# VectorE order around four attention groups: statistics, residual sum, value bias, weight peaks and unit factors at other levels, and the last weight product and magnitudes one group earlier

### Which function is being tuned?

```python
def step(state, qkvg):                                  # gated attention, S = 128
    qt, kt, vt, gt = qkvg
    state = gt[:, :, None] * state + kt[:, :, None] * vt[:, None, :]
    return state, jnp.einsum('bs,bst->bt', qt, state)
...
y = ln(x) + out @ Wo + bo
x = x + layernorm(y) * gamma + beta
...
def fp4_quant_dequant(x):                               # also of gate, up and down weights
    xb = x.reshape(shape[:-1] + (shape[-1] // 16, 16))
    scale = jnp.maximum(jnp.max(jnp.abs(xb), axis=-1, keepdims=True) / 6.0, 1e-12)
    idx = jnp.searchsorted(_MID, jnp.abs(xb / scale))
    return (_GRID[idx] * jnp.sign(xb) * scale).reshape(shape)
```

### What does the change do?

The order of several pieces of work is altered; every piece stays.

- Step 2: the reduction of the weight peaks moves from the end of step 1 to behind level 0. The copy of the unit factors goes on its own, behind level 1; the other ten small unit instructions go behind the statistics of y, ahead of level 4.
- Step 2: the statistics of group 3 move from ahead of level 4 to behind level 2.
- All steps: the sum x + y goes from ahead of level 2 to ahead of level 3.
- Step 1: the first values' bias goes from behind level 1 to behind level 2, and TensorE makes the last of the value tiles behind level 2.
- GpSimd's product for the third weight matrix is made in step 2 instead of step 3 (the addition of beta to group 1 takes its place in step 3), and ScalarE takes its magnitudes in step 3 ahead of the copy of normT instead of behind q.

```diff
--- before.py
+++ after.py
@@ -164,12 +164,14 @@
 
     LIFTED = 12
 
+    def units_on_vector(self, dve):
+        dve.wait_ge(self.unit_spread, 1)
+        self.nc.vector.tensor_copy(self.unit[:], self.unit_ps).then_inc(self.lift_ready, 1)
+
     def lifts_on_vector(self, dve):
 
         nc, unit, inv_unit, units, products, ready = self.nc, self.unit, self.inv_unit, self.units, self.products, self.lift_ready
         IB, XB = self.inter // QBLOCK, self.hidden // QBLOCK
-        dve.wait_ge(self.unit_spread, 1)
-        nc.vector.tensor_copy(unit[:], self.unit_ps).then_inc(ready, 1)
         nc.vector.memset(self.floors[:, IB:IB + XB], X_LIFT * SCALE_FLOOR).then_inc(ready, 1)
         nc.vector.memset(units[:, 3:4], -0.5).then_inc(ready, 1)
         nc.vector.memset(units[:, 4:5], LN_EPS * X_LIFT ** -2).then_inc(ready, 1)
@@ -412,8 +414,8 @@
     rounds = len(quantizer.rounds)
 
 
-    MULTIPLY_STEP, MAGNITUDE_STEP, ROUND_STEP = [0, 1, 3], [1, 2, 3], [1, 2, 3]
-    BETA_STEP = [1, 2, 4, 4]
+    MULTIPLY_STEP, MAGNITUDE_STEP, ROUND_STEP = [0, 1, 2], [1, 2, 3], [1, 2, 3]
+    BETA_STEP = [1, 3, 4, 4]
     MIDDLE = 4
 
     def rounds_at(k, place):
@@ -658,10 +660,12 @@
                 level(n, r, 1, 0)
                 level(n, r, 1, 1)
             if k == 1:
-                v_product(range(T // 2, T), 0, True)
+                v_product((T - 2,), 0, False)
             if k == 2:
                 quantizer.powers_on_tensor(pe)
             for i in range(2, 8):
+                if k == 1 and i == 3:
+                    v_product((T - 1,), 0, True)
                 if k >= 1 and a and i in (3, 4):
                     transposes(k, p, i - 3)
                 for half in range(HALVES):
@@ -759,6 +763,8 @@
                     act.wait_ge(y_done, k - 2)
                 nc.scalar.activation(outT, out_ps, ACT.Identity).then_inc(outT_ready, 1)
             if live(k, groups):
+                if k == MAGNITUDE_STEP[-1]:
+                    quantizer.magnitude_on_scalar(act, len(MAGNITUDE_STEP) - 1)
                 for c in range(DC):
                     act.wait_ge(normT_done, DC * k + c + 1)
                     if c == 0 and k >= 1:
@@ -770,7 +776,7 @@
                 if k >= 2:
                     act.wait_ge(out_done, k - 1)
                 nc.scalar.activation(qk[:, p, 0], proj_ps[:, 2], ACT.Identity, bias=b_qkg[:, 0:1]).then_inc(q_ready, 1)
-                if k in MAGNITUDE_STEP:
+                if k in MAGNITUDE_STEP[:-1]:
                     quantizer.magnitude_on_scalar(act, MAGNITUDE_STEP.index(k))
                 act.wait_ge(k_done, k + 1)
                 nc.scalar.activation(qk[:, p, 1], proj_ps[:, 0], ACT.Identity, bias=b_qkg[:, 1:2]).then_inc(k_ready, 1)
@@ -862,37 +868,7 @@
                     quantizer.round_on_vector(dve, ROUND_STEP.index(k), part)
                 low_parts(part)
 
-            decays(0)
-            decays(1)
-            if k == 1:
-                dve.wait_ge(bv_in, 16)
-                values(0, 0)
-            if k == 2:
-                quantizer.lifts_on_vector(dve)
-            if 0 in parts and live(k - 3, groups):
-                dve.wait_ge(scaled_ready, k - 2)
-                dve.wait_ge(beta_ready, k - 2)
-                xk = x_res[:, bass.ds((k - 3) * T, T), :]
-                nc.vector.tensor_tensor(xk, y[:], xk, ALU.add).then_inc(x1_ready, 1)
-            decays(2)
-            decays(3)
-            if c:
-
-                if k >= 3:
-                    dve.wait_ge(x1_ready, k - 2)
-                dve.wait_ge(y_done, k - 1)
-                dve.wait_ge(bo_ready, k - 1)
-                nc.vector.tensor_tensor(y[:], y_ps[:].rearrange("p b (t d) -> p (b t) d", d=D), residual[:, p],
-                                        ALU.add).then_inc(y_ready, 1)
-                dve.wait_ge(y_ready, k - 1)
-                for t in range(T):
-                    last = nc.vector.bn_stats(ybn[:, t], y[:, t])
-                last.then_inc(ybn_ready, 1)
-                dve.wait_ge(ybn_ready, k - 1)
-                for t in range(T):
-                    last = nc.vector.bn_aggr(y_mv[:, t], ybn[:, t])
-                last.then_inc(y_stats, 1)
-            if ahead:
+            def next_statistics():
                 if k == -1:
                     dve.wait_ge(x_first, 16)
                 else:
@@ -909,6 +885,45 @@
                 for t in range(T):
                     last = nc.vector.bn_aggr(x_mv[:, 1 - p, t], bn[:, t])
                 last.then_inc(x_stats, 1)
+
+            decays(0)
+            if k == 2:
+                quantizer.powers_on_vector(dve)
+            decays(1)
+            if k == 2:
+                quantizer.units_on_vector(dve)
+            decays(2)
+            if k == 1:
+                dve.wait_ge(bv_in, 16)
+                values(0, 0)
+            if k == 2:
+                next_statistics()
+            if 0 in parts and live(k - 3, groups):
+                dve.wait_ge(scaled_ready, k - 2)
+                dve.wait_ge(beta_ready, k - 2)
+                xk = x_res[:, bass.ds((k - 3) * T, T), :]
+                nc.vector.tensor_tensor(xk, y[:], xk, ALU.add).then_inc(x1_ready, 1)
+            decays(3)
+            if c:
+
+                if k >= 3:
+                    dve.wait_ge(x1_ready, k - 2)
+                dve.wait_ge(y_done, k - 1)
+                dve.wait_ge(bo_ready, k - 1)
+                nc.vector.tensor_tensor(y[:], y_ps[:].rearrange("p b (t d) -> p (b t) d", d=D), residual[:, p],
+                                        ALU.add).then_inc(y_ready, 1)
+                dve.wait_ge(y_ready, k - 1)
+                for t in range(T):
+                    last = nc.vector.bn_stats(ybn[:, t], y[:, t])
+                last.then_inc(ybn_ready, 1)
+                dve.wait_ge(ybn_ready, k - 1)
+                for t in range(T):
+                    last = nc.vector.bn_aggr(y_mv[:, t], ybn[:, t])
+                last.then_inc(y_stats, 1)
+            if ahead and k != 2:
+                next_statistics()
+            if k == 2:
+                quantizer.lifts_on_vector(dve)
             if k == 1:
                 quantizer.scales_on_vector(dve, 2)
                 quantizer.peaks_on_vector(dve)
@@ -963,8 +978,6 @@
                         last = nc.vector.scalar_tensor_tensor(leaving, state[:, r * T + t], tot[7][:, t:t + 1], update,
                                                               ALU.mult, ALU.add)
                     last.then_inc(state_ready, 1)
-            if k == 1:
-                quantizer.powers_on_vector(dve)
 
         return step
```

More of the change, by code:

```diff
@@ L863, in round_part @@
                 low_parts(part)
+            def next_statistics():
+                if k == -1:
+                    dve.wait_ge(x_first, 16)
+                else:
+                    dve.wait_ge(x_loaded[1 - p], 8 * (k + 1 - (1 - p)) + 16)
+                if k >= 0:
+                    dve.wait_ge(x_stats, k + 1)
+                if k >= 1:
+                    dve.wait_ge(x_shift_ready, k)
+                for t in range(T):
+                    if k == -1 and t == T // 2:
+                        dve.wait_ge(x_loaded[0], 16)
+                    nc.vector.bn_stats(bn[:, t], tile(k + 1, t)).then_inc(bn_ready, 1)
+                dve.wait_ge(bn_ready, T * (k + 2))
+                for t in range(T):
+                    last = nc.vector.bn_aggr(x_mv[:, 1 - p, t], bn[:, t])
+                last.then_inc(x_stats, 1)
             decays(0)
+            if k == 2:
+                quantizer.powers_on_vector(dve)
             decays(1)
+            if k == 2:
+                quantizer.units_on_vector(dve)
+            decays(2)
             if k == 1:
@@ L894, in step @@
                 last.then_inc(y_stats, 1)
-            if ahead:
[L896 to L903, removed]
-                for t in range(T):
[L905 to L908, removed]
-                for t in range(T):
-                    last = nc.vector.bn_aggr(x_mv[:, 1 - p, t], bn[:, t])
-                last.then_inc(x_stats, 1)
+            if ahead and k != 2:
+                next_statistics()
+            if k == 2:
+                quantizer.lifts_on_vector(dve)
             if k == 1:
```

### What did one profiled run look like?

One profiled execution on the slowest core, in us unless ns is written; L12 is line 12 of the kernel. 1 busy time (PEld: TensorE's weight loads), 2 busy tenths in 40 slices (PEclk: granted clock), 3 DMA queues, 4 the chain that ended last, 5 costly groups with the idle time before them and its releaser, 6 DMA issues. The chain is left out here.

```text
span 414.4 us, 9196 instructions; the slowest of 8 cores (406.3 to 414.4 us)
## 1 busy us (share of the span) xinstructions
PE 380.8 (92%) x3314; PEld 268.1 (65%) x3314; DVE 344.0 (83%) x676; ACT 246.6 (59%) x587; POOL 198.8 (48%) x308
## 2 busy tenths in 40 slices
PE   6788798997887899999999999989999899999996
PEld 5354565755666466677777777867766556666675
DVE  1689779889867998998888968984798999999992
ACT  3513524454268766576679647868759666765453
POOL 3530435324426666476456532474534455755440
PEclk9978768888888888899999999999999999999999
DMA  7760000000000006122122421130013232424311
GB/s 202 151 196 0 2 2 3 2 2 2 2 2 0 2 3 75 38 53 63 40 41 59 58 40 38 40 78 1 2 40 40 72 71 65 101 65 90 71 46 51
DMA packets 51791, 19.74 MB, mean 48 GB/s; under 512 B 47761, under 2 KB 50594, under 8 KB 51746
## 3 DMA queue, kind: packets, MB, share of 16 engines
q1 hardware_dynamic: 51458, 18.96, 21.6%
q10 hardware_dynamic: 288, 0.20, 0.2%
HBM read 5.64 MB, written 2.10 MB: 19 GB/s over the span
## 5 line engine op out<-in xcount | busy, mean ns | idle before, releaser
L1282 POOL TENSOR_TENSOR f_t<-f_t,f_inverse 128x256 f32<-128x256 f32 (+1 forms) x64 | 69.4, 1100 | 57.0 <-DVE f_inverse L1793 57.0
L1335 PE MATMUL banks<-gateT,f_xT 128*128 128x192 f16 (+1 forms) x384 | 67.3, 322 | 2.5 <-ACT f_xT L1496 1.6
L1335 PE MATMUL banks<-upT,f_xT 128*128 128x512 f16 (+1 forms) x384 | 64.8, 321 | 0.0
L1335 PEld LDWEIGHTS banks<-gateT,f_xT 128*128 128x128 f16 x384 | 33.8, 99 | 32.0 <-ACT f_xT L1496 11.0
L1742 DVE SCALAR_TENSOR_TENSOR f_total<-f_magic,f_t 128x960 f32<-128x960 f32 (+2 forms) x38 | 39.2, 1032 | 16.9 <-ACT f_magic L1504 16.2
L1335 PEld LDWEIGHTS banks<-upT,f_xT 128*128 128x128 f16 x384 | 35.1, 100 | 16.0 <-issue 3.7
L1717 DVE TENSOR_REDUCE f_scale<-f_t 128x60 f32<-128x960 f32 (+2 forms) x38 | 37.7, 993 | 5.2 <-ACT f_t L1541 2.6
L1529 ACT ACTIVATE f_silu<-banks,units 128x704 f32<-128x704 f32 x32 | 27.1, 847 | 23.7 <-PE banks L1335 23.0
L1496 ACT ACTIVATE f_xT<-banks 128x512 f16<-128x512 f16 x32 | 18.9, 592 | 36.8 <-PE banks L1329 36.7
L1756 DVE SCALAR_TENSOR_TENSOR f_on_grid<-f_magic,f_total 128x960 f16<-128x960 f32 (+2 forms) x38 | 38.8, 1021 | 0.6
L1504 ACT ACTIVATE f_magic<-f_t 128x256 f32<-128x256 f32 (+1 forms) x64 | 35.5, 594 | 4.7 <-POOL f_t L1282 2.9
(11 more groups left out here) (201 smaller groups left out, 828.6 us busy)
## 6 DMA issues: line engine op xcount, KB each, us to landing
out<-x_res SPq DMA_DIRECT2D x8, 256.0 KB, 2.4
x_res<-L_attn_a_x SPq DMA_DIRECT2D x3, 512.0 KB, 18.0
w_rows<-ffn_rows SPq DMA_DIRECT2D x1, 768.0 KB, 11.6
w_rows<-ffn_rows SPq DMA_DIRECT2D x1, 704.0 KB, 19.4
w_rows<-ffn_rows SPq DMA_DIRECT2D x1, 640.0 KB, 15.9
first_weights_sb<-first_weights SPq DMA_DIRECT2D x1, 578.0 KB, 7.9
x_res<-L_attn_a_x SPq DMA_DIRECT2D x2, 256.0 KB, 2.8
f_hT<-f_parts SPq DMA_TRANSPOSE x30, 2.8
```

The source lines that it names most:

```text
L1282: nc.gpsimd.tensor_tensor(t, t, broadcast(inverse[:, blocks].unsqueeze(2), [P, blocks.stop - blocks.start, QBLOCK]), ALU.mult).then_inc(t_ ...
L1335: last = nc.tensor.matmul(out[:, first:end], xT[:, n % 2, c], w[:, side, wc, first:end], start=j == 0, stop=j == len(passes) - 1)
```

### What were the times without the change?

| What | Value |
|---|---|
| median of three runs | 415.21 us |
| profiled execution | 416.21 us, span of its slowest core 414.4 us |
| spans of the eight cores | 406.3 to 414.4 us |
| granted TensorE clock, profiled core | 0.73 in 48 to 74 us, 0.81 in 74 to 98 us, 0.97 in 125 to 414 us |
| 20 to 28 us: TensorE / VectorE busy | 5.26 / 6.45 us of 8 |
| 28 to 48 us (rest of step 1) | 15.90 / 18.71 us of 20 |
| 48 to 74 us (step 2) | 23.59 / 21.25 us of 26 |
| 74 to 98 us (step 3) | 21.96 / 20.38 us of 24 |
| 98 to 125 us (step 4) | 23.22 / 21.51 us of 27 |
| 125 to 414 us | 276.33 / 247.38 us of 289 |

### Did it help?

Run time went down by 0.6%.

The changed kernel took 412.74 us (median of 22 runs), the kernel before 415.38 us (22 runs) beside it: ratio 0.994, 95% interval 0.9919 to 0.9961. It is faster by 2.6 us, or 0.6%. In some executions the cores of a die run at a lower clock and the time is some per cent longer; these are left out of every ratio and interval, so a ratio can differ from that of the two medians beside it.

What follows compares the result with a forecast made beforehand. It took steps 1 to 3 as bound by whichever of VectorE and TensorE is last, with only idle time to gain: 0.9 + 0.1 + 0.2 = 1.2 us off, predicting 413.8 us, range 412.0 to 415.6.

Steps and rivals of the forecast that it cites:

- the peaks kept TensorE waiting 0.91 us, and that wait goes: Step 2: the peaks ahead of level 0 kept TensorE waiting 0.91 us for level 1; moved, level 1 starts about 0.9 us earlier.
- the wait is worth the 0.9 us it lasts: Step 2: TensorE runs without a gap from level 1 to level 7, so the 0.9 us gained stays.
- TensorE's unbroken list allows only 0.9 us at level 7: Step 2: VectorE reaches level 4 some 1.5 us sooner, but TensorE's gapless work lets only 0.9 us through at level 7.
- in step 3 TensorE bounds level 7, so the magnitudes give 0 to 0.3 us: Step 3: VectorE's 1.30 us wait for the magnitudes goes, but it then waits for TensorE at level 7; gain 0 to 0.3 us.
- cores with a higher clock gain more, up to 2.5 us: Steps 1 to 3: cores with a higher clock are more VectorE-bound and gain up to 2.5 us.
- the sum: Whole kernel: 0.9 us from step 2, 0.1 from step 1 and 0.2 from step 3 make 1.2 us off.
- step 1 gives nearly nothing: Step 1: the value bias no longer waits 1.21 us, but level 3 still hangs on TensorE; gain 0.1 us.
- carried unchanged to the end: After steps 1 to 3: the 1.2 us gain stays the same to the kernel's end.
- the way to slower, where the sum x + y makes VectorE late for level 3 and the fuller stretch gets a lower clock: Steps 3 and 4: the 1.2 us sum delays level 3 and TensorE's clock drops, ending at 417 us; slower by over 0.5%: 0.07.

### Why was the prediction right in direction and too small in size?

**The main cause.** The change gains because it takes away a 0.91 us wait of TensorE, which held TensorE at half its clock, or was followed by a fall to it, in the part that runs the second group through its eight levels of products (step 2). TensorE waited there, ahead of level 1, for VectorE, which first reduced the three weight peaks with two tiny instructions and only then did its part of level 0.

- Moving only these two instructions behind VectorE's part of level 0 took the kernel to 0.995 of before (0.9911 to 0.9988).
- Filling the same wait with five idle products, with nothing moved, took it to 0.9948 (0.9912 to 0.9984).
- Undoing only the part with the peaks and unit factors in the changed kernel left no gain (1.0044, 0.9992 to 1.0097).
- The full change is at 0.994 (0.9919 to 0.9961).

The spans of single cores say the same with less noise. The median core took 411.3 us before, 408.5 with the peaks' reduction moved alone, 408.6 with the idle products, 407.75 with the full change and 411.0 with the peaks and unit factors put back. So the wait gives about 2.8 of the 3.6 us. Of the cores that had no lower clock all along, with the wait in place 4 of 12 had a stretch of about 14 us at half clock, and 2 others fell to half clock within some 1 us of its end; in the six profiles without the wait, or with it filled, none of 46 cores did either.

The Trainium skill, in TensorE: Matmul & The Clock Gate, "HAM oscillation — how this bites in real kernels", tells of waits between groups of matmuls that put TensorE back to its half rate, so that the next group starts at it. Its waits are for transfers and last 3 to 5 us. The trace agrees in direction, with a much shorter wait: with five idle products in the 0.91 us wait, step 2 went from 27.1 to 24.8 and 24.9 us.

**Step: the peaks kept TensorE waiting 0.91 us, and that wait goes.** Right, and it was the right place to look. On cores at full clock 0.30 us of it stays.

**Step: the wait is worth the 0.9 us it lasts.** This is the term that was mis-sized. Step 2 shrank by 3.3 us (27.14 to 23.82 us, median of the cores). Moving the peaks alone gave 3.5 us there by the median and 2.7 us by the mean (26.77 to 24.08 us). At full clock the same move is worth only 0.6 us (24.18 to 23.56 us), so by the means some 2.1 us of it are clock. That the time still fell inside the stated range is partly luck: this term was too small, and part of what it left out was lost again in the later layers (below).

**Step: TensorE's unbroken list allows only 0.9 us at level 7.** Wrong. I took the list's length in the trace of one core, which had a clock of 0.73 in that stretch, as a property of the work. The same products are shorter at full clock, and then VectorE bounds the step: TensorE waits for it at level 5, for 0.81 us already in the kernel before (core 6), and for 0.47 us in the changed one (core 0). The line before, then after:

```profile
58.09 0.33 PE L555 MATMUL banks<-qk 128*32 128x32 f32 x16 [0.81 <-DVE total L836]
```
```profile
58.66 0.33 PE L557 MATMUL banks<-qk 128*32 128x32 f32 x16 [0.47 <-DVE total L842]
```

At full clock the statistics in their new place are worth 1.3 us (24.45 us with them put back, 23.11 with them moved). Most of that pays for the unit instructions (eleven besides the copy, 1.1 us in all), which now stand ahead of level 4: with the peaks' reduction moved alone step 2 takes 23.55 us at full clock, so all other moves of the change together give 0.4 us there.

**Step: in step 3 TensorE bounds level 7, so the magnitudes give 0 to 0.3 us.** Wrong for the same reason. With the third weight product and the magnitudes put back, step 3 took 22.9 us at full clock and 22.0 with them early: 0.86 us. TensorE's limit was seen at a clock of 0.81.

**Step: cores with a higher clock gain more, up to 2.5 us.** Wrong, it is the other way round. In step 2 the cores at full clock gained 1.1 us (24.18 to 23.11), those with a granted clock of 0.86 or 0.87 some 2.5 us (26.9 to 24.4), and the two at 0.76, which took 28.2 and 28.3 us, have no counterpart any more.

**Step: the sum.** The terms add up to 1.2 us off 415.2, which is 414.0; the forecast of 413.8 lies 0.2 us lower without a term of its own.

**Step: step 1 gives nearly nothing.** Right. From VectorE's level 0 to its masked product behind level 7, step 1 took 20.56 us before and 20.70 after, medians of the cores.

**Step: carried unchanged to the end.** Wrong. The feed-forward and state-space layers took 283.75 us before and 285.10 after by the median. Five of the eight cores lose 1.7 us in one place near 275 us, where TensorE falls to half clock after a 1.24 us wait for a transfer; cores 0, 5 and 7 pass the same wait at full clock. The two kinds of core after the change, first core 4, then core 0:

```profile
273.16 2.63 PE L1398 MATMUL banks<-downT,w_magic 128*128 128x256 f16 x12 [1.24 <-DMA w_magic<-f_parts]
```
```profile
270.45 1.48 PE L1398 MATMUL banks<-downT,w_magic 128*128 128x256 f16 x12 [1.24 <-DMA w_magic<-f_parts]
```

The twelve products take 2.63 or 1.48 us. Before, one core (with a lower clock all along) took longer there, 2.23 us. So a stage that the change doesn't touch gives back some of the gain. Why these cores fall and the others not, after the same list of work, is open. The loss goes with the changed kernel and not with the gain: these products take over 1.9 us on 20 of the 32 cores in the profiles of the full change and of the changed kernel with one part undone (5 for the full change, 7 with the statistics put back, 5 with the peaks put back, 3 with the third product put back), but on 3 of 32 in the profiles of before, of the peaks' reduction alone and of the idle products. Each kernel has one such profile here (the idle products two). Putting the peaks or the statistics back does not take the loss away, and no run undoes the moves that all four share, the sum x + y and step 1's bias.

**Step: the way to slower, where the sum x + y makes VectorE late for level 3 and the fuller stretch gets a lower clock.** It did not come about. In step 3 VectorE still waited 0.15 us for TensorE ahead of level 3; in step 4 it started level 3 right behind the sum, and TensorE's first wait for VectorE there, 0.98 us, is as long as before. The granted clock rose instead of falling. Step 4 shrank (27.08 to 26.02 us). On cores with a clock of 0.87 it took 27.2 us before and 27.1 after, and at full clock 25.9 us both in the changed kernel and in the kernel before with idle products, so its gain is clock too; its cause wasn't isolated, and with the magnitudes put back it stayed.

**What the other moves add.** By the ratios the full change (0.994) and the peaks alone (0.995) can't be told apart, and putting the statistics or the magnitudes back gave 0.9934 and 0.9915 with intervals about 1% wide. The spans of single cores resolve it better, though the kernels were not all timed in the same set of runs: the median core takes 1.7 us more with the statistics put back (409.45 against 407.75 us), 1.15 us more with the third product and the magnitudes put back (408.9), and 0.75 us more with the peaks' reduction alone (408.5). With the 3.25 us for the peaks and unit instructions put back (411.0) these sum to far more than the gain of 3.6 us, and no run here shows how the parts depend on each other.

### What carries over to other kernels?

A wait of TensorE is priced by what follows it, not by its length: the 0.91 us wait here went with stretches of about 14 us at half clock on some cores, where none lasted over 7 us without it. Two tiny instructions of another engine ahead of TensorE's next input were then worth more (2.8 us) than the statistics, magnitudes and all other moves added to them (0.75 us). Before saying that TensorE bounds a stage, read the granted clock of that stage on every core, and compare durations at full clock. The same mean clock is not enough: in the same work (five idle products apart) a stretch of about 7 us at half clock cost 2.7 us where it lay at 50 to 58 us (two cores before, 26.9 against 24.2 us) and 1.2 us where it lay at 43 to 53 us (with idle products, 25.3 against 24.2 us). A few idle products in the wait are a quick test of such a theory, for they move no work: here level 1 came less than 0.1 us later by them, and step 2 took the same 24.2 us at full clock. When the slowest of eight cores sets the time and the runs are few, the spans of all the cores say more than the time of the kernel.

### What did the runs show of the hardware that I had not expected?

- At half clock the four output products took 2.08 us and at full clock 1.10 us, in the same place of step 2. The cores of the kernel before, which run the same list, differ by 4.2 us in step 2: 24.18 us at full clock on core 6, 28.33 us with a granted clock of 0.76 on core 1.
- Cores of one run fall to half clock at different places: after the change cores 0 and 6 pass all of step 2 at full clock, core 2 is at 0.52 from 48 to 52 us.
- Keeping TensorE busy for 1.27 us with products of zeros went with a full clock some 6 us sooner on one core (at about 53 instead of 59 us), and made the kernel 0.5% faster without touching its work.
- The same waits do not lead to a fall on every core: before, TensorE waited 0.8 and 0.9 us within 3 us on cores 2, 6 and 7; cores 2 and 7 fell from full to half clock within about 1 us of the second wait, and core 6 kept the full clock.
